# A Mamba-2 mixer with an int4 FFN: the last unit's transposes on TensorE, and part of the second norm on ScalarE

## Chip, core and metric

The kernel runs on one core of a Trainium2 chip. The metric is the device time of one execution in microseconds (us), taken as the median of three runs. The engines are TensorE (PE; its weight loads are PEld), VectorE (DVE), ScalarE (ACT), GpSimd (POOL) and SyncE (SP), which issues all DMAs.

## What is computed

The input x has two batches of 512 tokens of 512 numbers, 1024 rows in all. The kernel computes two residual steps, each with a norm before and one after:

```python
x = x + layernorm(mixer(layernorm(x)))
x = x + layernorm(ffn(layernorm(x)))
# mixer, per head (64 heads of 64, 8 groups with their own B and C of 128):
#   gate, x, B, C, dt = in_proj(h); x, B, C = silu(conv4(x, B, C))
#   state = state * exp(dt * A) + dt * x (outer) B;  y = state . C + D * x
#   out = out_proj(rmsnorm_of_the_group(y) * norm_weight * silu(gate))
# ffn: (silu(h @ Wg) * (h @ Wu)) @ Wd, with int4 weights and a scale per 128 columns
```

## The kernel before

**Units and chunks.** The mixer runs over 16 units, one for each group and batch (unit = 2 x group + batch; the last is unit 15, group 7 of the second batch), and in each unit over four chunks of 128 tokens. The code is written out in program order: each engine's block has a loop `body(g)` over `steps(g)`, and semaphores alone couple the engines. While the chunks of one unit run, PE also computes the ten projection tiles of the next unit (`project`, `SLOTS`), ACT and DVE their convolution and gate. In the last unit there is no next one, so only the chunk work is left.

**One chunk.** Step c of a unit handles chunk c and prepares chunk c+1. On DVE: the sum of PE's in-chunk product with the skip term (L1483), the state's share (L1489, L1492), the new state (L1498, L1501), then for the next chunk `operands`: x, which was stored to DRAM and comes back in 32x32 blocks into `land`, is transposed within the blocks (L1449) so that tokens lie on partitions, and multiplied by dt (L1452). `matrix` masks the product of B and C (L1464) and multiplies it into the decays (L1467), `state_operand` transposes B (L1458). Then `gather_out` adds the output product of the chunk before to `oacc` (L1440).

On PE a step has the sum of squares of the chunk before (L658), the in-chunk product (L697, once the decays are masked), the state's product (L705), the state's update (L714), B times C for the next chunk (L682) and `out_project` of the chunk before: twelve products of 128x512, since every 32-bit operand is split into a high and a low half (L587 to L589). On ACT: the eight differences (L906) and the exponential (L912) of the next chunk's decays, the square of y (L980), the high half of z (L994). On POOL: y times gate (L1182), the halving sums of the squares (L1187, L1190), the weighted x and the decayed state (L1157, L1160), the skip term D * x of the next chunk (L1144), the low half of z (L1196), which `out_project` waits for.

**The second norm.** In group 7, whose sums complete `oacc`, the FFN's input is made tile by tile (tile t = 128 tokens; tiles 0 to 3 are the first batch) in steps behind the chunk that completed it. Part 0 is the mixer's output norm statistics (L1285 to L1291, with POOL's power L1113), part 1 the residual (`add_input`, L1550) and its statistics, part 2 the norm into `xin` (L1296), part 3 the transpose on PE (`transpose_x2`, L739), the copy as high half on ACT (L1007) and the difference as low half on DVE (L1570):

```python
if last_group(g):
    for p in (3, 2):
        for t in tiles_in_part(p, [b * NC + c - 1]):
            x2_part(p, t)
```

Tile t has part 2 two steps and part 3 three steps after its chunk. So the steps of unit 15 and the one before them carry both parts of tiles 0 to 3. The FFN starts with parts for the first batch alone; its evictions stand behind the tail of the norm in DVE's queue. Its products are L772 and L773.

**Memory.** `dt_tab` is in PSUM bank 4. Banks 0 to 2 serve the projections; in the last unit bank 1 takes `out_project` and bank 2 the transposed tiles 0 to 3, and bank 0 is unused.

The numbers of the lines below are those that the profile names.

## Time and profile before

| | |
|---|---|
| median of three runs | 1040.61 us (1039.24 to 1040.97) |
| the profiled execution, and its span | 1040.53 us, 1038.6 us |
| busy share of the span | PE 95%, DVE 86%, POOL 70%, ACT 65% |
| chain of waits, by engine | PE 83%, DVE 8%, POOL 4% |
| matmul rows L587 to L589 in that chain | 19% each |

The busy shares are means over the whole span; the page's 40 slices of 26 us tell its stages apart. The last unit runs from about 814 to 849 us. A row's duration reaches from its start to its end, and rows of one engine overlap a little, so the time that an instruction holds its engine is read from one start to the next.

### The profile page before, as it was taken

What the parts mean: (1) busy time and instruction counts of PE and PEld (TensorE: products, weight loads), DVE (VectorE), ACT (ScalarE), POOL (GpSimd) and SP (SyncE); (2) the same over time, 40 slices, a digit from 0 to 9 for tenths busy, and PEclk for the clock granted to TensorE, in tenths of its full rate; (3) what the DMA queues carried; (4) which work ended last, traced back from release to release, by engine and by line L of the source; (5) the groups of instructions that cost most, each with busy time, mean ns of one, the idle gap of its engine ahead of it and who ended that gap; (6) DMA issues with size and microseconds to landing.
All of it is one profiled execution on the core that took longest, in us unless ns stands there. A gap on an engine that the chain in (4) does not pass through costs nothing.

```text
span 1038.6 us, 17553 instructions
## 1 busy us (share of the span) xinstructions
PE 990.3 (95%) x5256; PEld 802.6 (77%) x5256; DVE 888.4 (86%) x1376; ACT 673.4 (65%) x1269; POOL 725.2 (70%) x681
## 2 busy tenths in 40 slices
PE   5899999999999999999999999999999778999994
PEld 4678888888888888888888888888888656777883
DVE  6879898989888888888888979798989998888887
ACT  3767676766767676757675767666755636787753
POOL 4357676777677767767776677576764865999996
PEclk9999999999999999999999999999999988999998
DMA  6256746564655556656655574657455621222212
GB/s 233 81 130 177 185 121 160 144 161 125 148 153 139 137 144 170 143 132 159 165 135 129 160 171 131 131 154 177 124 119 142 135 82 32 71 64 78 71 52 81
DMA packets 291869, 136.28 MB, mean 131 GB/s; under 512 B 169792, under 2 KB 260032, under 8 KB 291776
## 3 DMA queue, kind: packets, MB, share of 16 engines
q1 hardware_dynamic: 291776, 135.17, 50.4%
q8 instruction: 43, 0.70, 0.3%
q14 instruction: 50, 0.41, 0.1%
HBM read 111.52 MB, written 23.59 MB: 130 GB/s over the span
## 4 chain that ended last, share of the span: by engine, by line
PE 83%; DVE 8%; POOL 4%; issue 2%; ACT 1%; DMA 1%; SPq 0%; DVEq 0%; POOLq 0%; ACTq 0%
PE pair L587 19%; PE pair L589 19%; PE pair L588 19%; PE pair L697 6%; PE pair L772 5%; PE pair L773 5%; PE pair L705 5%; PE pair L714 4%; POOL xin L1264 3%; PE pair L682 1%; DVE ln_st L1285 1%; POOL d_acc L1264 1%; DVE acc L1318 1%; PE pair L658 1%; DVE oacc L1550 1%
## 5 line engine op out<-in xcount | busy, mean ns | idle before, releaser
L587 PE MATMUL pair<-xT_hi,w_hi 128*128 128x512 f32 x640 | 255.9, 400 | 4.0 <-DVE xc L1339 4.0
L589 PE MATMUL pair<-xT_hi,w_lo 128*128 128x512 f32 x640 | 250.4, 391 | 0.0
L588 PE MATMUL pair<-xT_lo,w_hi 128*128 128x512 f32 x640 | 250.1, 391 | 0.0
L1318 DVE SCALAR_TENSOR_TENSOR acc<-pair,par,acc 128x511 f32<-128x511 f32 (+2 forms) x288 | 213.8, 747 | 22.9 <-ACT acc L872 15.8
L906 ACT ACTIVATE cumb<-cumb,tab 128x128 f32<-128x128 f32 x512 | 155.9, 390 | 0.4 <-DMA cumb<-cum_dram 0.4
L1182 POOL TENSOR_TENSOR zbuf<-ybuf,gate 128x512 f32<-128x512 f32 x64 | 83.1, 1299 | 102.5 <-DVE ybuf L1492 94.9
L587 PEld LDWEIGHTS pair<-xT_hi,w_hi 128*128 128x128 f32 x640 | 120.7, 189 | 28.2 <-issue 5.1
L589 PEld LDWEIGHTS pair<-xT_hi,w_lo 128*128 128x128 f32 x640 | 120.5, 188 | 25.9
L588 PEld LDWEIGHTS pair<-xT_lo,w_hi 128*128 128x128 f32 x640 | 120.8, 189 | 23.5
L872 ACT ACTIVATE acc<-pair,par 128x512 f32<-128x512 f32 x96 | 74.5, 776 | 60.9 <-PE pair L589 55.8
L1196 POOL TENSOR_TENSOR z_lo<-zbuf,z_hi 128x512 fp32r<-128x512 f32 x64 | 83.4, 1303 | 40.8 <-ACT z_hi L994 40.7
L587 PE MATMUL pair<-wo_hi,z_hi 128*128 128x512 f32 x256 | 102.1, 399 | 1.5 <-issue 1.4
L589 PE MATMUL pair<-wo_hi,z_lo 128*128 128x512 f32 x256 | 100.1, 391 | 0.0
L588 PE MATMUL pair<-wo_lo,z_hi 128*128 128x512 f32 x256 | 99.9, 390 | 0.0
L994 ACT ACTIVATE z_hi<-zbuf 128x512 fp32r<-128x512 f32 x64 | 40.4, 632 | 90.6 <-PE pair L589 89.0
L884 ACT ACTIVATE pair<-acc 128x512 f32<-128x512 f32 x93 | 55.2, 593 | 61.8 <-DVE acc L1318 60.0
L772 PE MATMUL pair<-xT_hi,f_hi 128*128 128x512 f32 x224 | 91.0, 406 | 2.7 <-DVE f_g L1593 2.5
L1118 POOL TENSOR_TENSOR w_lo<-w_raw,w_hi 128x512 fp32r<-128x512 f32 x72 | 91.2, 1289 | 0.0
L773 PE MATMUL pair<-xT_lo,f_hi 128*128 128x512 f32 x224 | 88.8, 396 | 0.0
L1467 DVE TENSOR_TENSOR cumb<-cumb,pair 128x1024 f32<-128x1024 f32 x64 | 78.2, 1222 | 6.7
L1339 DVE SCALAR_TENSOR_TENSOR xc<-pair,acc 128x512 f32<-128x512 f32 x93 | 63.4, 682 | 12.9 <-ACT pair L884 10.7
L1166 POOL TENSOR_TENSOR rms<-rms,mhalf 128x1 f32<-128x1 f32 x64 | 35.2, 550 | 55.4 <-DVE rms L1430 55.4
(156 smaller groups left out, 2215.8 us busy)
## 6 DMA issues: line engine op xcount, KB each, us to landing
cumb<-cum_dram SPq DMA_DIRECT2D x64, 512.0 KB, 6.4
xs_dram<-xc SPq DMA_DIRECT2D x80, 256.0 KB, 3.7
w_raw<-in_win SPq DMA_DIRECT2D x72, 256.0 KB, 3.2
land<-xs_dram SPq DMA_DIRECT2D x256, 64.0 KB, 2.9
ecum<-ecum_dram SPq DMA_DIRECT2D x96, 128.0 KB, 3.9
wo_raw<-in_wo SPq DMA_DIRECT2D x30, 256.0 KB, 4.1
f_q<-in_gu_q SPq DMA_DIRECT2D x14, 512.0 KB, 3.5
f_q<-in_dn_q SPq DMA_DIRECT2D x14, 256.0 KB, 2.6
```

Source lines behind the costliest of these rows:

```text
L587: nc.tensor.matmul(o, l_hi, r_hi, start=first, stop=False)
L588: nc.tensor.matmul(o, l_hi, r_lo, start=False, stop=False)
L589: return nc.tensor.matmul(o, l_lo, r_hi, start=False, stop=final)
L772: nc.tensor.matmul(o, f_hi[:, i % 2, w], xT_hi[:, k, s], start=True, stop=False)
L773: last = nc.tensor.matmul(o, f_hi[:, i % 2, w], xT_lo[:, k, s], start=False, stop=True)
L872: nc.scalar.activation(acc[:, k % 2, :], bank[BANKS[n]][:], ACT.Identity, scale=par[:, u // NB, p0 + TAPS - 1:p0 + TAPS], bias=par[:, u // ...
L906: last = nc.scalar.activation(cumb[:, c % 2, h, :], cumb[:, c % 2, h, :], ACT.Relu, scale=-1.0, bias=tab[:, u, CUM, c, h:h + 1])
L1118: nc.gpsimd.tensor_tensor(w_lo[:, n, :, :].rearrange("p k c -> p (k c)"), src, w_hi[:, n, :, :].rearrange("p k c -> p (k c)").bitcast(F32) ...
L1182: nc.gpsimd.tensor_tensor(zbuf[:], ybuf[:], gate[:, b, :, c * Q:(c + 1) * Q], ALU.mult).then_inc(z_done, 1)
L1196: nc.gpsimd.tensor_tensor(z_lo[:], zbuf[:], z_hi[:].bitcast(F32), ALU.subtract).then_inc(z_lo_done, 1)
L1318: last = nc.vector.scalar_tensor_tensor(out=acc[:, k % 2, d:L], in0=bank[BANKS[n]][:, 0:L - d], scalar=par[:, u // NB, p0 + TAPS - 1 - d:p ...
L1467: nc.vector.tensor_tensor(cumb[:, c % 2, :, :], cumb[:, c % 2, :, :], smask.unsqueeze(1).broadcast_to([P, HG, Q]), ALU.mult).then_inc(m_do ...
```

## The change

Four things move, all for unit 15 and for tiles 0 to 3 of the second norm:

- x of chunks 1 to 3 is transposed by PE out of the conv tile into bank 0 (`transpose_chunk`), and B of chunks 1 and 2 into a free quarter of the bank of B times C. DVE's dt product reads the PSUM bank, with dt copied to SBUF (`dt_last`) a unit earlier, and DVE copies B. The loads of their blocks go.
- The skip term of chunks 1 to 3 is made by ACT in four pieces, not by POOL.
- The norm of tiles 0 to 3 is made by ACT with a scale and a shift; DVE computes the shift alone (`shift_high`).
- Their low half: PE writes the tile with plain products by the identity, adds the negated high half behind `out_project` (`take_high_x2`), and ACT copies the rest.

```diff
+
+        def by_pe(u, c):
+
+            return u == NU - 1 and c > 0
...
-                        load_x_blocks(u, c + 2, q + 2, 0)
-                        if c + 2 < NC - 1:
+                        if not by_pe(u, c + 2):
+                            load_x_blocks(u, c + 2, q + 2, 0)
+                        if c + 2 < NC - 1 and not by_pe(u, c + 2):
                             load_x_blocks(u, c + 2, q + 2, 1)
...
-                            load_x_blocks(u + 1, 1, q + 2, 0)
-                            load_x_blocks(u + 1, 1, q + 2, 1)
+                            if not by_pe(u + 1, 1):
+                                load_x_blocks(u + 1, 1, q + 2, 0)
+                                load_x_blocks(u + 1, 1, q + 2, 1)
...
+                if by_pe(u, c) and c < NC - 1:
+                    nc.tensor.transpose(B_S[:, 3 * Q:4 * Q], xc[:, b, 0, s], ident)
                 nc.tensor.matmul(B_S[:, 0:Q], xc[:, b, 0, s], xc[:, b, 1, s], start=True, stop=True).then_inc(st_done, 1)
...
+            def transpose_chunk(b, c, u, q):
+
+                s = slice(c * Q, (c + 1) * Q)
+                pe.wait_ge(xc_done, (NU - 1) * NTILE + ALL_CONV)
+                pe.wait_ge(xdt_done, q)
+                for k in range(CT):
+                    last = nc.tensor.transpose(bank[0][:, k * P:(k + 1) * P], xc[:, b, 2 + k, s], ident)
+                last.then_inc(xpe_done, 1)
...
                     if not first:
                         sum_squares(q - 1)
+                    if c < NC - 1 and by_pe(u, c + 1):
+                        transpose_chunk(b, c + 1, u, q + 1)
...
                     if not first:
                         out_project(g if b or c else g - 1, q - 1, u * (NC - 1) + min(c + 1, NC - 1))
+                    if last_group(g):
+                        for t in tiles_in_part(3, [b * NC + c - 1]):
+                            take_high_x2(t)
...
+                    o, x_part = x2_bank(t)[:, k * P:(k + 1) * P], xin[:, t % 4, k * P:(k + 1) * P]
+                    if t < NC:
+                        last = nc.tensor.matmul(o, x_part, ident, start=k == 0, stop=k == KT - 1)
+                    else:
+                        last = nc.tensor.transpose(o, x_part, ident)
                 last.then_inc(x2tp, 1)
+
+            def take_high_x2(t):
+
+                pe.wait_ge(minus_done, 1)
+                pe.wait_ge(xt_hi_done, NT + t + 1)
+                nc.tensor.matmul(x2_bank(t)[:], minus[:], xT_hi[:, :, t * P:(t + 1) * P], start=False, stop=True,
+                                 skip_group_check=True).then_inc(x2_less, 1)
...
+                    if nxt and by_pe(nxt[2], nxt[1]):
+                        skip_term(*nxt, q + 1)
+                    if last_group(g):
+                        for t in tiles_in_part(3, [b * NC + c - 1]):
+                            low_x2(t)
+                        for t in tiles_in_part(2, [b * NC + c - 1]):
+                            if t < NC:
+                                norm_x2(t)
+                    if u == NU - 2 and c == 0:
+                        nc.scalar.activation(minus[:], ident, ACT.Copy, scale=-1.0).then_inc(minus_done, 1)
...
+            def skip_term(b, c, u, q):
+
+                act.wait_ge(sq_done, q)
+                act.wait_ge(z_done, q)
+                for k in range(CT):
+                    last = nc.scalar.activation(ybuf[:, k, :], xc[:, b, 2 + k, c * Q:(c + 1) * Q], ACT.Copy,
+                                                scale=par[:, u // NB, PD + k:PD + k + 1])
+                last.then_inc(dx_done, 1)
+
+            def norm_x2(t):
+
+                k = NT + 2 * t + 1
+                act.wait_ge(x2_shift, t + 1)
+                act.wait_ge(s_xin[t % 4], 16)
+                nc.scalar.activation(xin[:, t % 4, :], oacc[:, t, :], ACT.Identity, scale=ln_rs[:, k:k + 1],
+                                     bias=ln_ve[:, k:k + 1]).then_inc(x2n_done, 1)
+
+            def low_x2(t):
+
+                act.wait_ge(x2_less, t + 1)
+                nc.scalar.activation(xT_lo[:, :, t * P:(t + 1) * P], x2_bank(t)[:].rearrange("p (k i) -> p k i", k=KT),
+                                     ACT.Copy).then_inc(xt_lo_done, 1)
...
                         state_terms(*nxt, q + 1)
-                        skip_term(*nxt, q + 1)
+                        if not by_pe(nxt[2], nxt[1]):
+                            skip_term(*nxt, q + 1)
...
                 nd = u * (NC - 1) + c
-                dve.wait_ge(s_land[0], (q + 1) * 64)
                 wait(dve, yd_done, q)
                 wait(dve, xw_done, nd)
-                nc.vector.transpose(xdt[:].rearrange("p h d -> p (h d)"), land[:, 0:CT, :].rearrange("p k i -> p (k i)")
-                                    ).then_inc(xt_done, 1)
-                dve.wait_ge(xt_done, q + 1)
-                nc.vector.tensor_tensor(xdt[:], xdt[:], dt_tab[:, u, c, :].unsqueeze(2).broadcast_to([P, HG, HD]), ALU.mult
+                if by_pe(u, c):
+                    dve.wait_ge(dt_copied, 1)
+                    dve.wait_ge(xpe_done, c)
+                    x_tok = bank[0][:].rearrange("p (h d) -> p h d", h=HG)
+                else:
+                    dve.wait_ge(s_land[0], (q + 1) * 64)
+                    x_tok = xdt[:]
+                    nc.vector.transpose(xdt[:].rearrange("p h d -> p (h d)"), land[:, 0:CT, :].rearrange("p k i -> p (k i)")
+                                        ).then_inc(xt_done, 1)
+                    dve.wait_ge(xt_done, q + 1)
+                table = dt_last[:, c, :] if by_pe(u, c) else dt_tab[:, u, c, :]
+                nc.vector.tensor_tensor(xdt[:], x_tok, table.unsqueeze(2).broadcast_to([P, HG, HD]), ALU.mult
                                         ).then_inc(xdt_done, 1)
...
+            def state_operand_by_pe(c, u, q):
+
+                dve.wait_ge(st_done, q + 1)
+                dve.wait_ge(dh_done, u * (NC - 1) + c)
+                nc.vector.tensor_copy(btok[:], B_S[:, 3 * Q:4 * Q]).then_inc(bt_done, 1)
...
                     if nxt:
                         operands(*nxt, q + 1)
+                    if nxt and c < NC - 2 and by_pe(u, c + 1):
+                        state_operand_by_pe(c + 1, u, q + 1)
                     if nxt and c < NC - 1:
                         matrix(*nxt, q + 1)
-                        if c < NC - 2:
+                        if c < NC - 2 and not by_pe(u, c + 1):
                             state_operand(*nxt, q + 1)
                     if first:
                         dve.wait_ge(s_scr, 32)
+                    if u == NU - 2 and c == 0:
+                        nc.vector.tensor_copy(dt_last[:], dt_tab[:, NU - 1, :, :]).then_inc(dt_copied, 1)
...
                         for p in (3, 2):
                             for t in tiles_in_part(p, [b * NC + c - 1]):
-                                x2_part(p, t)
+                                if t >= NC:
+                                    x2_part(p, t)
+                                elif p == 2:
+                                    shift_high(t)
                     if not first:
                         gather_out(g if b or c else g - 1, (b * NC + c - 1) % NT, q - 1)
...
+            def shift_high(t):
+
+                k = NT + 2 * t + 1
+                dve.wait_ge(rstd, k + 1)
+                nc.vector.scalar_tensor_tensor(out=ln_ve[:, k:k + 1], in0=ln_mv[:, k, 0:1], scalar=-1.0, in1=ln_rs[:, k:k + 1],
+                                               op0=ALU.mult, op1=ALU.mult).then_inc(x2_shift, 1)
+
             def x2_part(p, t):
 
                 if p == 2:
+                    dve.wait_ge(x2n_done, t)
                     normalize(NT + 2 * t + 1, xin[:, t % 4, :], oacc[:, t, :]).then_inc(x2n_done, 1)
```

DVE in the step of chunk 1, before: from the state to the mean square.

```order
L1501 TENSOR_TENSOR hst<-pair,hdec 128x512
L1449 STREAM_TRANSPOSE xdt<-land 128x512
L1452 TENSOR_TENSOR xdt<-xdt,pair 128x512
L1464 TENSOR_TENSOR pair<-pair,con 128x128
L1467 TENSOR_TENSOR cumb<-cumb,pair 128x1024
L1458 STREAM_TRANSPOSE btok<-land 128x128
L1570 TENSOR_TENSOR xT_lo<-pair,xT_hi 128x4x128
L1296 TENSOR_SCALAR xin<-oacc,ln_mv,ln_rs 128x512
L1440 SCALAR_TENSOR_TENSOR oacc<-pair,rms,oacc 128x512
L1550 SCALAR_TENSOR_TENSOR oacc<-oacc,ln_rs,xin 128x512
L1430 TENSOR_SCALAR rms<-pair 128x1
```

The same stretch of DVE after the change (L1529 is the dt product, L1541 the copy of B, L1657 the shift).

```order
L1584 TENSOR_TENSOR hst<-pair,hdec 128x512
L1529 TENSOR_TENSOR xdt<-pair,dt_last 128x512
L1541 COPY btok<-pair 128x128
L1547 TENSOR_TENSOR pair<-pair,con 128x128
L1550 TENSOR_TENSOR cumb<-cumb,pair 128x1024
L1657 SCALAR_TENSOR_TENSOR ln_ve<-ln_mv,ln_rs 128x1
L1510 SCALAR_TENSOR_TENSOR oacc<-pair,rms,oacc 128x512
L1640 SCALAR_TENSOR_TENSOR oacc<-oacc,ln_rs,xin 128x512
L1500 TENSOR_SCALAR rms<-pair 128x1
```

The transpose of x, the low half and the norm are gone; the copy of B stands ahead of the mask, the shift behind the masked product.

PE in the same step, before: from the sum of squares of chunk 0 to the first row of `out_project`.

```order
L658 MATMUL pair<-con,ysq 128x1
L697 MATMUL pair<-cumb,xdt 64x128 x8
L705 MATMUL pair<-xc,hst 128x128 x4
L714 MATMUL pair<-xw,btok 128x512
L682 MATMUL pair<-xc 128x128
L739 MATMUL pair<-con,xin 128x128 x4
L587 MATMUL pair<-wo_hi,z_hi 128x512
```

PE after the change, from the negated high half of tile 0 (L776) on; L705 is now the transpose of x, L693 that of B, L767 the tile of the second norm.

```order
L776 MATMUL pair<-xT_hi,minus 128x512
L668 MATMUL pair<-con,ysq 128x1
L705 MATMUL pair<-con,xc 128x128 x4
L720 MATMUL pair<-cumb,xdt 64x128 x8
L728 MATMUL pair<-xc,hst 128x128 x4
L737 MATMUL pair<-xw,btok 128x512
L693 MATMUL pair<-con,xc 128x128
L694 MATMUL pair<-xc 128x128
L767 MATMUL pair<-con,xin 128x128 x4
L597 MATMUL pair<-wo_hi,z_hi 128x512
```

Two sets of transposes came in, L705 ahead of the in-chunk product and L693 ahead of B times C; the product L776 stands behind the output product of the step before.

ACT before, from the square of chunk 1 to that of chunk 2.

```order
L980 ACTIVATE ysq<-ybuf 128x512
L1007 ACTIVATE xT_hi<-pair 128x4x128
L994 ACTIVATE z_hi<-zbuf 128x512
L906 ACTIVATE cumb<-cumb,tab 128x128 x8
L912 ACTIVATE cumb<-cumb 128x1024
L980 ACTIVATE ysq<-ybuf 128x512
```

ACT after the change, the same stretch (L1056 skip term, L1071 low half, L1065 norm, L942 differences).

```order
L1016 ACTIVATE ysq<-ybuf 128x512
L1076 ACTIVATE xT_hi<-pair 128x4x128
L1030 ACTIVATE z_hi<-zbuf 128x512
L1056 ACTIVATE ybuf<-xc,par 128x128 x4
L1071 ACTIVATE xT_lo<-pair 128x4x128
L1065 ACTIVATE xin<-oacc,ln_ve,ln_rs 128x512
L942 ACTIVATE cumb<-cumb,tab 128x128 x8
L948 ACTIVATE cumb<-cumb 128x1024
L1016 ACTIVATE ysq<-ybuf 128x512
```

Six instructions now stand between the high half of z (L1030) and the differences of chunk 3.

## Rows read from the trace of the kernel before

**Rows 1.** The page, slices of the span: one digit per slice, tenths.

```profile
PEclk9999999999999999999999999999999988999998
```

**Rows 2.** Stretches: length, then busy (xcount) of each engine, PEclk, DMA.

```profile
823.10:833.30 10.20, 7.81 (x48) 5.69 (x49) 9.92 (x22) 5.25 (x12) 9.29 (x12) 1.00 0.73 201
833.30:843.50 10.20, 7.48 (x42) 6.26 (x40) 9.92 (x21) 2.69 (x4) 6.22 (x8) 0.75 0.25 79
...
855.00:860.00 5.00, 1.57 (x8) 0.72 (x7) 4.83 (x14) 2.73 (x4) 1.71 (x3) 0.88 0.00 0
860.00:865.00 5.00, 4.55 (x11) 3.58 (x12) 4.27 (x7) 1.73 (x3) 1.60 (x2) 0.50 0.00 0
```

**Rows 3.** Groups by line on DVE, 809.5 to 843.6: busy us, mean ns | idle.

```profile
L1296 DVE TENSOR_SCALAR xin<-oacc,ln_mv,ln_rs 128x512 f32<-128x512 f32 x4 | 3.6, 898 | 0.0
...
L1449 DVE STREAM_TRANSPOSE xdt<-land 128x512 f32<-128x512 f32 x3 | 2.1, 700 | 0.0
...
L1570 DVE TENSOR_TENSOR xT_lo<-pair,xT_hi 128x512 fp32r<-128x512 f32 x3 | 2.0, 662 | 0.0
...
L1458 DVE STREAM_TRANSPOSE btok<-land 128x128 f32<-128x128 f32 x3 | 0.9, 304 | 0.0
L1464 DVE TENSOR_TENSOR pair<-pair,con 128x128 f32<-128x128 f32 x3 | 0.9, 293 | 0.0
...
L1291 DVE TENSOR_SCALAR ln_ve<-ln_mv 128x1 f32<-128x1 f32 x8 | 1.1, 145 | 0.0
```

**Rows 4.** Timeline of DVE from chunk 2's first sum: start us, us, row.

```profile
833.27 0.69 DVE L1483 TENSOR_TENSOR ybuf<-pair,ybuf 128x512 f32<-128x512 f32 x1
...
837.62 1.22 DVE L1467 TENSOR_TENSOR cumb<-cumb,pair 128x1024 f32<-128x1024 f32 x1
838.75 0.68 DVE L1570 TENSOR_TENSOR xT_lo<-pair,xT_hi 128x512 fp32r<-128x512 f32 x1
839.36 1.10 DVE L1296 TENSOR_SCALAR xin<-oacc,ln_mv,ln_rs 128x512 f32<-128x512 f32 x1
840.38 0.74 DVE L1440 SCALAR_TENSOR_TENSOR oacc<-pair,rms,oacc 128x512 f32<-128x512 f32 x1
...
843.50 0.69 DVE L1483 TENSOR_TENSOR ybuf<-pair,ybuf 128x512 f32<-128x512 f32 x1
...
844.90 0.69 DVE L1492 TENSOR_TENSOR ybuf<-ybuf,pair 128x512 f32<-128x512 f32 x1
...
853.64 0.74 DVE L1440 SCALAR_TENSOR_TENSOR oacc<-pair,rms,oacc 128x512 f32<-128x512 f32 x1
```

**Rows 5.** Timeline of PE, chunk 1's turn, chunk 3, FFN: start us, us, row.

```profile
818.67 0.38 PE L658 MATMUL pair<-con,ysq 128*128 128x1 f32 x2 [2.52 <-POOL ysq L1190]
...
820.00 1.16 PE L705 MATMUL pair<-xc,hst 128*128 128x128 f32 x8
...
822.08 0.60 PE L739 MATMUL pair<-con,xin 128*128 128x128 f32 x4
823.64 0.47 PE L587 MATMUL pair<-wo_hi,z_hi 128*128 128x512 f32 x1 [0.96 <-issue]
...
826.25 0.39 PE L589 MATMUL pair<-wo_hi,z_lo 128*128 128x512 f32 x1
...
840.80 2.08 PE L705 MATMUL pair<-xc,hst 128*128 128x128 f32 x8
...
860.45 0.80 PE L772 MATMUL pair<-xT_hi,f_hi 128*128 128x512 f32 x1 [2.10 <-DVE f_g L1593]
```

**Rows 6.** The page, groups of ACT by line.

```profile
L906 ACT ACTIVATE cumb<-cumb,tab 128x128 f32<-128x128 f32 x512 | 155.9, 390 | 0.4 <-DMA cumb<-cum_dram 0.4
...
L872 ACT ACTIVATE acc<-pair,par 128x512 f32<-128x512 f32 x96 | 74.5, 776 | 60.9 <-PE pair L589 55.8
...
L994 ACT ACTIVATE z_hi<-zbuf 128x512 fp32r<-128x512 f32 x64 | 40.4, 632 | 90.6 <-PE pair L589 89.0
```

**Rows 7.** Timeline of POOL, the last low half of z.

```profile
848.21 1.27 POOL L1196 TENSOR_TENSOR z_lo<-zbuf,z_hi 128x512 fp32r<-128x512 f32 x1
```

8 lines of the change are left out of this document (5 added, 3 removed).

## The prediction, made before the result was known

> **What bounds the kernel now.** I read four views in this order: the page's slices, the busy time of each engine by stretch, the groups by line on VectorE (DVE), and the timelines of DVE, TensorE (PE) and the others around the last unit. The slices show PE at its full clock but for the last slice and one dip, four fifths through [rows 1]. There the last unit runs: no projection is left to fill PE, and only its four chunks 0 to 3 go from engine to engine. The stretches say who sets their pace. From one chunk's first DVE instruction to the next chunk's, DVE is busy 9.92 of 10.20 us, PE 7.5 to 7.8, POOL 6.2 to 9.3, ScalarE (ACT) 2.7 to 5.3 [rows 2]. DVE's rows follow each other without a gap through chunk 2 [rows 4]. So in this unit the time is the sum of DVE's instructions, and one taken off DVE shortens it until another engine is late.
>
> **The change, part by part.**
>
> *Off DVE.* The turn of chunk 2 lasts from 833.27 to 843.50, 10.23 us. In it the low half of a normalised tile holds DVE from 838.75 to 839.36, 0.61 us, the second norm from 839.36 to 840.38, 1.02 [rows 4], and the block transpose, whose successor waits for its end, 0.70 [rows 3]. All three go. In the whole unit before chunk 3's first sum there are three transposes, three low halves and four norms. By their groups [rows 3], a row overlapping its successor by 0.08 us where nothing is waited for (838.75 + 0.68 against 839.36 [rows 4]): transposes 2.1; low halves 2.0 - 0.24 = 1.75; norms 3.6 - 0.32 = 3.3. Sum 7.15.
>
> *Onto DVE.* Four products on 128x1 for the shift. The nearest row is L1291, 145 ns [rows 3], about 0.1 from start to start: 0.4. The transpose of B becomes a copy out of PSUM ahead of the mask: 304 ns against 293 for the row that reads the same 128x128 from PSUM [rows 3], nothing. The product with dt reads x from PSUM and dt from SBUF instead of the other way round: nothing. So DVE alone loses 7.15 - 0.4 = 6.75 us up to chunk 3's first sum, and its turn in chunk 2 falls from 10.23 to 10.23 - 2.33 + 0.1 = 8.0.
>
> *Onto PE.* A turn of PE, as chunk 1 shows it, goes from the sum of squares (818.67) to the transposes of the second norm (822.08), 3.41 us, four transposes 0.36, then the output product from 823.64 to 826.25 and 0.23 more, 2.84 [rows 5]: 6.6 us. The change adds four transposes of x (0.36; four take 0.60 with their latency), one of B (0.1), writes the second norm's four as plain fp32 products, which the 8-for-4 row shows at 1.16 against 0.60 (+0.56), and one product with minus the identity (0.3, a 128x512 row is 0.4): +1.3, so 7.9 us, and about 8.5 with 0.1 for each of six more waits. Cover: PE waits at the head of each turn now. That cover is used up: at 7.9 PE is level with DVE's 8.0 and costs nothing, at 8.5 it makes DVE wait 0.5 us at its gather in two turns, 1.1 in all. Queued behind the gather are the residual, the statistics and the next chunk's sum, so such a wait is on the path.
>
> The row for four transposes says 0.15 us each with latency [rows 5]. The Trainium skill ("TensorE: Matmul & The Clock Gate", Part 4: PE-mode transpose) gives about 275 ns for one within a kernel; by that price, an estimate, the five new ones are 1.4 us, PE's turn about 8.9, and 2 us of the gain would go, 1036.0 in all. I keep the row, which is the same operation at the same place.
>
> *Onto ACT.* The skip term in four pieces: 390 ns each, 155.9/512 = 0.30 from start to start [rows 6], 1.2 us. The norm with scale and bias lies between 0.63 (L994, plain) and 0.78 (L872, both from a table) [rows 6]; I take 0.6 to 0.7 in the stream. The low half is a plain copy of that size, 0.55. They stand behind the high half of z, which waits for the output product, and ahead of the next chunk's eight differences and exponential. From the product's end to the finished exponential: 0.55 + 1.2 + 0.55 + 0.65 + 2.4 + 1.06 = 6.4 us. DVE starts its gather at that end and wants the exponential for the masked product, which is the last 1.22 of its turn but for the shift (837.62 [rows 4]): 8.0 - 1.2 - 0.1 = 6.7 us later. Slack 0.3: hidden, but barely; without the cover every tenth is paid in two turns.
>
> *Off POOL and SP.* POOL drops one 128x512 product in three chunks ahead of the low half of z, so that half is earlier and no output product waits for it. SP drops the loads of chunks 1 to 3; the queue behind them (decays, first FFN weights, the residual's tiles) moves earlier. Both worth nothing on the path beyond not being late. The copies of dt and of minus the identity lie a unit earlier, under PE's projections: nothing.
>
> *The tail.* From the last sum (844.90 + 0.69 = 845.59) DVE reaches the last gather at 853.64, 8.05 us later [rows 4]. The chain that it must follow is shorter: z's low half ends at 848.21 + 1.27 = 849.48 [rows 7], the output product takes 2.84 + 0.2 to be seen, 7.0 us after the sum. With one more low half (0.6) and a wait for ACT's copy gone from DVE, the gather comes at that 7.0: 1.0 us gained. Behind it nothing changes: the first FFN eviction on DVE still follows the last statistics, PE waits for it (2.10 us before 860.45 [rows 5]), and the FFN shifts as a whole.
>
> *Sum.* At best 6.75 + 1.0 = 7.8 us; with PE at 8.5 a turn 6.7; with PE and ACT both a little late 4. I take 6.5, near the middle case, since each hand-off between engines that is new here costs something that no row shows. The profiled execution took 1040.53 us, 0.08 under the median of the three runs, so 1040.5 - 6.5 = 1034.0 us, 4 to 7.8 us of gain giving 1032.7 to 1036.5.
>
> **Rivals.**
>
> *Another engine sets the turn.* ACT or PE, not DVE, ends last in chunks 1 to 3. For it: slacks of 0.3 and about 0. Against it: both have idle time to begin with [rows 2]. If ACT's chain is 0.6 to 1.0 longer than its slack in two turns and PE costs its 1.1, the gain is 3.5 to 5: about 1036.5.
>
> *The FFN's start gets its clock back.* From 860 to 865 the granted clock is 0.50, the 1.2 GHz level, after 5 us in which PE was busy 1.57 [rows 2]. Five us at half speed lose 2.5; if the shift avoids that, the time is 1031.5. Against it: the same waits stand before it.
>
> *No change.* DVE's time becomes waiting somewhere the rows don't show, or the FFN's start hangs on a load: within 2.1 us (0.2%, about what a measurement of this kernel tells from nothing). Against it: DVE's tail is what PE waits for at 860.45.
>
> *Slower: PE drops to 1.2 GHz in the chunks.* Between 833 and 843 the granted clock already averages 0.75 [rows 2]; the four state products of chunk 3 take 2.08 instead of 1.16 us [rows 5]. PE is now as long as DVE, so a low clock is no longer hidden. A whole turn at the low level costs nearly double its 7.9, some 6.5 more: one such turn eats the gain, two end at about 1040.5 - 6.5 + 13 = 1047. It decides from more than one turn on. Against it: PE is busier in these turns than before, and as it was, the turn of chunk 1 ran at 1.00 throughout [rows 2]. The Trainium skill (same page and part) says that transposes do not count as PE being busy in the same way, which would speak for this rival; most of PE's added time here is plain products.
>
> **How the numbers follow.** Forecast (gain 5.5 to 7.8) 0.58; another engine sets the turn 0.24; the FFN's clock comes back 0.08; no change 0.06; slower 0.04. Faster by over 0.2%: 0.58 + 0.24 + 0.08 = 0.90; within 0.06; slower 0.04. The range leaves out the last two and the far edge of the second and third: 1031.2 to 1037.2.
>
> **What would show it.** Right: chunk to chunk on DVE about 8 to 8.5 us, DVE's first FFN eviction near 853, FFN rows as long as before. Each step: no block transpose or low half in chunks 1 to 3 on DVE; ACT's pieces 0.3 us each; waits of DVE at the gather under 0.6; PE's turn 7.9 to 8.5 us at a granted clock of 1.0. Wrong: the mask on DVE waiting for ACT's exponential, the gather waiting a microsecond or more for PE, or long products between 815 and 845.

## The result, and the profile after

The changed kernel takes 1037.01 us (median of seven runs, 1036.88 to 1037.57) against 1040.61; the ratio is 0.9968, 95% interval [0.9958, 0.9978]. The medians differ by 3.6 us, where 6.5 were forecast; the ratio and its interval stand for 3.3 us, 2.3 to 4.4. The profiled execution took 1036.88 us, its span is 1035.0.

Two profiled executions can't be subtracted from end to end here. Up to the masked product of chunk 0 in unit 15, which the change does not touch, before takes 808.21 us and after 807.16, and the same changed kernel in a second profile 808.50. The difference arises at the start: at the very first masked product (64.66 before, 63.60 after) it is there whole, and from there to unit 15 it stays the same. In the two profiles of the changed kernel DVE's wait for a tile of x there ends at 7.60 and at 8.45. So every stretch below starts at the masked product of chunk 0 in unit 15. **A** is from there to the start of chunk 3's first sum, **B** from the end of chunk 3's last sum to the start of the last gather, **D** from DVE's first FFN eviction to the end of the span. In the two profiles of the changed kernel A is 31.50 and 31.52, B 9.21 and 9.20, D 178.93 and 177.80. Two kernels below that leave A's code alone have 31.65 and 31.68 there, so in A a difference of two tenths tells nothing.

| | before | after | forecast |
|---|---|---|---|
| A, turns of chunks 0 to 2 | 35.29 | 31.50 | 35.29 - 6.75 = 28.54 |
| B, tail | 8.05 | 9.21 | 7.0 |
| last gather to first FFN eviction | 6.02 | 6.10 | as before |
| D, FFN and the rest | 178.94 | 178.93 | as before |

A won 3.8 instead of 6.75 and B lost 1.2 instead of winning 1.0. Together the change gained 2.6 us, and the other 1.05 us between the two profiles lie at the start. The page's slices show the dip of [rows 1] in one slice instead of two.

```profile
PEclk9999999999999999999999999999999998999998
```

The stretches to set beside [rows 2]: the turns of chunks 0, 1 and 2 by DVE's first sums, the tail B, and the FFN's start. Columns as there.

```profile
813.05:820.41 7.36, 5.74 (x37) 4.44 (x36) 7.22 (x17) 5.97 (x16) 7.26 (x9) 0.86 0.59 157
820.41:830.13 9.72, 9.72 (x65) 7.99 (x64) 8.83 (x19) 6.55 (x15) 8.10 (x10) 0.93 0.47 135
830.13:838.66 8.53, 8.22 (x59) 6.68 (x58) 8.29 (x18) 7.92 (x18) 5.36 (x7) 1.00 0.01 3
840.76:849.97 9.21, 6.59 (x24) 4.67 (x23) 5.00 (x12) 3.78 (x6) 5.94 (x7) 0.81 0.38 134
...
856.40:861.40 5.00, 4.53 (x11) 3.57 (x12) 4.29 (x7) 1.75 (x3) 1.59 (x2) 0.50 0.00 0
```

The turns last 7.36, 9.72 and 8.53 us. In the second PE is busy throughout at a mean clock of 0.93 and DVE is idle for 0.9; in the tail the clock is 0.81. The FFN's start is at 0.50, the 1.2 GHz level, just as in the last line of [rows 2].

The groups of DVE from 806 to 839 (busy us, mean ns), to set beside [rows 3]:

```profile
L1640 DVE SCALAR_TENSOR_TENSOR oacc<-oacc,ln_rs,xin 128x512 f32<-128x512 f32 x4 | 5.0, 1259 | 0.0
...
L1510 DVE SCALAR_TENSOR_TENSOR oacc<-pair,rms,oacc 128x512 f32<-128x512 f32 x4 | 3.0, 741 | 0.0
...
L1657 DVE SCALAR_TENSOR_TENSOR ln_ve<-ln_mv,ln_rs 128x1 f32<-128x1 f32 x4 | 1.2, 304 | 0.0
...
L1541 DVE COPY btok<-pair 128x128 f32<-128x128 f32 x2 | 0.6, 281 | 0.0
```

L1296, L1449 and L1570 are gone from this stretch as forecast, and the copy of B costs its 281 ns. But the residual (L1640) has a mean of 1259 ns; before, the same row (L1550) took 740 to 870 in these turns. And the shift takes 304 ns in the mean, where the forecast took 145 from L1291. The timeline says which of them, beside [rows 4]:

```profile
817.32 1.37 DVE L1640 SCALAR_TENSOR_TENSOR oacc<-oacc,ln_rs,xin 128x512 f32<-128x512 f32 x1
...
821.75 0.70 DVE L1572 TENSOR_TENSOR pair<-pair,ecum 128x512 f32<-128x512 f32 x1 [0.65 <-PE pair L728]
...
826.09 0.78 DVE L1657 SCALAR_TENSOR_TENSOR ln_ve<-ln_mv,ln_rs 128x1 f32<-128x1 f32 x1
826.80 0.74 DVE L1510 SCALAR_TENSOR_TENSOR oacc<-pair,rms,oacc 128x512 f32<-128x512 f32 x1
...
835.62 1.33 DVE L1640 SCALAR_TENSOR_TENSOR oacc<-oacc,ln_rs,xin 128x512 f32<-128x512 f32 x1
...
849.97 0.75 DVE L1510 SCALAR_TENSOR_TENSOR oacc<-pair,rms,oacc 128x512 f32<-128x512 f32 x1 [1.75 <-PE pair L599]
```

And POOL at the same times:

```profile
817.10 1.04 POOL L1226 TENSOR_TENSOR xw<-xdt,tab 128x512 f32<-128x512 f32 x1
818.11 1.49 POOL L1229 TENSOR_TENSOR hdec<-hst,tab 128x512 f32<-128x512 f32 x1
...
825.81 1.05 POOL L1226 TENSOR_TENSOR xw<-xdt,tab 128x512 f32<-128x512 f32 x1
...
835.12 1.28 POOL L1266 TENSOR_TENSOR z_lo<-zbuf,z_hi 128x512 fp32r<-128x512 f32 x1
```

The shift on 128x1 starts at 826.09 and ends at 826.87, which is where POOL's product for the state ends (825.81 + 1.05). The residual starts at 817.32 inside POOL's xw, which ends at 818.14, and ends 0.55 us later; the POOL row behind it takes 1.49 instead of 1.05. The one at 835.62 outlasts POOL's low half (to 836.40) by 0.55. The gather at 826.80, with one operand in PSUM, stands beside POOL too and keeps its 0.74. The rows that stretch have two operands in SBUF. The Trainium skill ("SBUF — State Buffer", section "Who interferes with whom") states this as a rule: a DVE instruction with two SBUF inputs contends with a GpSimd instruction that reads SBUF, and so do those forms of tensor_scalar that run in a two-port mode, each blocking the other for a whole instruction. These rows agree with it.

On PE, beside [rows 5]:

```profile
817.20 0.38 PE L668 MATMUL pair<-con,ysq 128*128 128x1 f32 x2 [1.62 <-POOL ysq L1259]
...
818.00 1.71 PE L720 MATMUL pair<-cumb,xdt 128*64 128x128 f32 x16
819.64 2.08 PE L728 MATMUL pair<-xc,hst 128*128 128x128 f32 x8
...
844.07 0.38 PE L668 MATMUL pair<-con,ysq 128*128 128x1 f32 x2 [1.54 <-POOL ysq L1259]
...
846.51 0.63 PE L597 MATMUL pair<-wo_hi,z_hi 128*128 128x512 f32 x1
...
856.87 0.80 PE L808 MATMUL pair<-xT_hi,f_hi 128*128 128x512 f32 x1 [2.10 <-DVE f_g L1691]
```

After 1.62 us without work the in-chunk product takes 1.71 us and the state's product 2.08; a turn later these rows are at 1.09 and 1.16. From 818.7 to 821.5 the granted clock is 0.50. DVE waits 0.65 for the second row (821.75). After 1.54 us without work most rows of the last output product take 0.63 instead of 0.39, again at 0.50, and DVE waits 1.75 at its last gather (849.97 above). In the kernel before PE waited 1.08 us at that place, and those rows took 0.40. The length of one wait does not decide it, though: ahead of chunk 1's turn the kernel before waited even longer, 2.52 us, and the state's product behind it ran at 1.16 [rows 5].

POOL is late in the tail as well:

```profile
840.83 1.51 POOL L1251 TENSOR_TENSOR zbuf<-ybuf,gate 128x512 f32<-128x512 f32 x1 [0.57 <-DVE ybuf L1575]
842.30 1.17 POOL L1256 TENSOR_TENSOR ysq<-ysq 128x256 f32<-128x256 f32 x1
```

These rows took 1.30 and 0.73 in the kernel before. Now DVE's norm (840.67 to 841.21) and its residual (842.08 to 842.89) lie beside them, as the low half that held these two back is gone from DVE. The low half of z ends 4.49 us after the last sum instead of 3.89.

### The profile page after: what moved, and what is told of

Read it like the earlier page. It is cut to its first block, busy times and chain, and to the rows that moved or that the text cites. A ratio compares the mean times of both kernels' runs of the same rounds, so it can differ in the third digit from the quotient of the medians.

```text
span 1035.0 us, 17623 instructions
## 1 busy us (share of the span) xinstructions
PE 993.2 (96%) x5290; PEld 805.9 (78%) x5290; DVE 883.1 (85%) x1370; ACT 682.2 (66%) x1290; POOL 723.2 (70%) x678
## 4 chain that ended last, share of the span: by engine, by line
PE 87%; DVE 8%; issue 2%; ACT 1%; POOL 1%; DMA 0%; SPq 0%; DVEq 0%; POOLq 0%; ACTq 0%
PE pair L597 19%; PE pair L599 18%; PE pair L598 18%; PE pair L720 6%; PE pair L808 5%; PE pair L809 5%; PE pair L728 5%; PE pair L737 4%; PE pair L827 2%; PE pair L828 2%; DVE acc L1388 2%; PE pair L694 1%; DVE ln_st L1355 1%; PE pair L668 1%; DMA oacc<-in_x 0%
## 5 line engine op out<-in xcount | busy, mean ns | idle before, releaser
L942 ACT ACTIVATE cumb<-cumb,tab 128x128 f32<-128x128 f32 x512 | 156.0, 390 | 0.0
L597 PEld LDWEIGHTS pair<-xT_hi,w_hi 128*128 128x128 f32 x640 | 120.4, 188 | 28.4 <-issue 5.5
L1030 ACT ACTIVATE z_hi<-zbuf 128x512 fp32r<-128x512 f32 x64 | 40.5, 633 | 92.3 <-PE pair L599 90.4
L1550 DVE TENSOR_TENSOR cumb<-cumb,pair 128x1024 f32<-128x1024 f32 x64 | 78.2, 1222 | 6.6
```

The costliest lines, as they stand in the source:

```text
L597: nc.tensor.matmul(o, l_hi, r_hi, start=first, stop=False)
L942: last = nc.scalar.activation(cumb[:, c % 2, h, :], cumb[:, c % 2, h, :], ACT.Relu, scale=-1.0, bias=tab[:, u, CUM, c, h:h + 1])
L1550: nc.vector.tensor_tensor(cumb[:, c % 2, :, :], cumb[:, c % 2, :, :], smask.unsqueeze(1).broadcast_to([P, HG, Q]), ALU.mult).then_inc(m_do ...
```

## The experiments

Theory 1: VectorE's rows with two SBUF operands wait for GpSimd; a row taken away hands that wait to the next. Theory 2: PE idles at the head of a turn and in the tail, falls to 1.2 GHz, and since PE and DVE are now level this is on the path. Rival to both: some part of the change is worthless because ScalarE's chain, or DVE's own rows, set the pace.

| kernel | time | ratio, 95% interval | A | B | D |
|---|---|---|---|---|---|
| changed, again | 1037.17 | 0.9971 [0.9960, 0.9983] | 31.52 | 9.20 | 177.80 |
| fill_chunk1 | 1037.71 | 0.9973 [0.9961, 0.9985] | 31.44 | 9.82 | 177.69 |
| fill_tail | 1035.09 | 0.9952 [0.9937, 0.9966] | 31.65 | 7.67 | 177.96 |
| fill_ffn | 1036.20 | 0.9963 [0.9950, 0.9976] | 31.68 | 9.20 | 177.63 |
| fill_all | 1034.80 | 0.9945 [0.9929, 0.9962] | 31.42 | 7.66 | 177.60 |
| one_input | 1034.29 | 0.9941 [0.9924, 0.9957] | 30.60 | 7.21 | 178.84 |
| best_a | 1032.33 | 0.9922 [0.9908, 0.9935] | 28.40 | 7.20 | 177.61 |
| best_b | 1031.00 | 0.9910 [0.9897, 0.9924] | 28.41 | 7.25 | 177.67 |
| norm_on_dve | 1037.05 | 0.9971 [0.9958, 0.9983] | 31.98 | 9.21 | 177.72 |
| norm_best | 1034.42 | 0.9942 [0.9929, 0.9956] | 31.74 | 7.21 | 177.70 |
| skip_on_pool | 1037.90 | 0.9973 [0.9963, 0.9983] | 32.38 | 9.04 | 179.08 |
| xb_only | 1039.13 | 0.9987 [0.9978, 0.9996] | 34.45 | 7.91 | 179.03 |
| zlo_small (one run) | 1036.41 | | 30.34 | 8.67 | 178.62 |
| before_ffn | 1040.05 | 0.9995 [0.9986, 1.0005] | 35.29 | 8.05 | 177.92 |

All ratios are against the kernel before. The start up to chunk 0's masked product took between 807.04 and 808.90 us in these profiles, without a pattern, so a median alone tells about a microsecond.

**The changed kernel again** (`after_again`, no edit).

> The changed kernel itself, next to the others on one chip. What is asked: how far its start-up varies (from the start to the masked product of the last unit's chunk 0, 807.16 us in its first profile and 807.4 to 808.9 in the seven experiments so far), and whether the stretch from there to the end (227.84) repeats. If the start-up is chance, the median stays within 0.7 us of 1037.0 and the stretch is 227.8 within 0.3, but for the FFN's low-clock spell, which took 1.2 us less in some of the experiments; if the changed kernel starts earlier by itself, 807.2 comes again.

Median 1037.17; the start was 1.34 us later and the FFN's low-clock spell 1.1 shorter. So the start is chance, and A and B repeat to 0.02. Against the runs of the kernel before that were taken beside it (median 1040.14) the gain is 3.0 us.

**Products to keep PE awake in chunk 1's turn** (`fill_chunk1`).

```diff
+                    if u == NU - 1 and c == 1:
+                        fill(5)
                     if not first:
                         sum_squares(q - 1)
...
+            def fill(n):
+                for _ in range(n):
+                    nc.tensor.matmul(B_DT[:], wo_hi[:, 1, 0, 0:P], wo_hi[:, 1, 1, :], start=True, stop=True)
```

> The changed kernel with five extra 128x512 products on TensorE, into a PSUM bank that is idle there, ahead of the sum of squares in the turn of chunk 1, where TensorE sat idle for 1.62 us (815.4 to 817.2). Low-clock theory: that idle stretch is why the rows behind it ran at the 1.2 GHz level; L720 goes back from 1.71 to 1.09 us, L728 from 2.08 to 1.16, VectorE's wait of 0.65 us behind L728 goes, and the time falls by 0.5 to 0.7 us (1036.3 to 1036.5). Rival, VectorE alone sets the pace and the clock there is covered: the rows of TensorE get shorter but the time stays within 0.2 us. Rival, the idle stretch is not the cause: L720 and L728 stay at 1.7 and 2.1.

PE behind the five products (first row):

```profile
816.85 1.32 PE L702 MATMUL pair<-wo_hi 128*128 128x512 f32 x5
...
819.52 1.09 PE L727 MATMUL pair<-cumb,xdt 128*64 128x128 f32 x16
820.54 1.16 PE L735 MATMUL pair<-xc,hst 128*128 128x128 f32 x8
```

The rows fell to 1.09 and 1.16, the wait of 0.65 went, and the stretch from masked product to masked product in that turn fell from 9.50 to 8.77. A did not fall: chunk 2's shift now starts 0.06 us behind POOL's low half (835.58 to 836.85) and waits for its end, which costs 0.5 us more in that turn than the residual's wait there did; another 0.2 went in the turn ahead of unit 15, which the fillers do not touch.

```profile
835.64 1.22 DVE L1664 SCALAR_TENSOR_TENSOR ln_ve<-ln_mv,ln_rs 128x1 f32<-128x1 f32 x1
836.79 0.74 DVE L1517 SCALAR_TENSOR_TENSOR oacc<-pair,rms,oacc 128x512 f32<-128x512 f32 x1
837.45 0.73 DVE L1647 SCALAR_TENSOR_TENSOR oacc<-oacc,ln_rs,xin 128x512 f32<-128x512 f32 x1
```

B grew by 0.6, as PE idled 1.47 and 1.54 us in the tail and eleven of the twelve rows of the last output product were slow. So filling the wait takes the low clock away, and curing it in this place alone is worth nothing: 1037.71, where 1036.3 to 1036.5 were expected. The first rival had forecast no gain, but for another reason, since DVE's wait for PE did go. Whether the transposes that the change puts ahead of these rows have a share in the low clock, no run separates.

**The same in the tail** (`fill_tail`).

```diff
             groups(body)
+            fill(6)
             sum_squares(NU * NC - 1)
             transpose_x2(NC)
+            fill(2)
             out_project(...)
```

> The changed kernel with six extra 128x512 products on TensorE ahead of the last sum of squares and two ahead of the last output product, where TensorE sat idle for 0.68 and 1.54 us (841.4 to 844.1). Low-clock theory: the rows of the last output product go back from 0.63 to 0.39 us each, the product ends 1.5 us earlier, and from VectorE's last sum (840.76) to its last gather (849.97) it takes about 7.6 us instead of 9.21; the time falls by 1.3 to 1.6 us (1035.4 to 1035.7). Rival, the low half of z on GpSimd (ends at 845.25) sets the tail and the clock only fills the wait: under 0.4 us. If the products delay the sum of squares, up to 0.4 of the gain goes.

```profile
846.89 0.47 PE L597 MATMUL pair<-wo_hi,z_hi 128*128 128x512 f32 x1
847.20 0.40 PE L598 MATMUL pair<-wo_lo,z_hi 128*128 128x512 f32 x1
```

The output product runs at 0.39 to 0.47 a row, and DVE's wait at the last gather falls to 0.17. B is 7.67 instead of 9.21. The clock theory holds in the tail; the forecast of 7.0 is still missed by 0.7. That rest is POOL's: its two rows take 1.51 and 1.19 here too, and the low half of z ends 4.52 us after the last sum, 0.63 later than in the kernel before.

**The same at the FFN's start** (`fill_ffn`, and `before_ffn` with the same lines in the kernel before).

```diff
                 hidden(p, 0)
+                if p == 0:
+                    pe.wait_ge(ms_done, NU * NC)
+                    fill_ffn(6)
...
+                    if (p, m, k) == (0, 1, 1):
+                        fill_ffn(9)
```

> The changed kernel with extra 128x512 products on TensorE at the start of the first FFN part (six behind its first hidden tiles, nine behind the first product of the next), where TensorE waited 1.44 and 2.10 us and the rows from 856.87 to about 862 then ran at 0.63 us instead of 0.39, as in the kernel before. Low-clock theory: that spell goes, about 5 us at half speed, and since the FFN is bound by TensorE from there on the time falls by 1.5 to 2.5 us (1034.5 to 1035.5). Rival, the FFN's start is set by the evictions on VectorE and ScalarE: rows get shorter, time within 0.4 us. If the fillers run into the products that are ready, a loss of up to 1 us.

> The kernel before with the extra products at the FFN's start alone. Its low-clock spell there is as long as the changed kernel's (11 rows of 0.63 us), so the products should bring 1.0 to 1.3 us: 1039.0 to 1039.5, and the stretch from the FFN's first eviction on VectorE to the end 177.6 instead of 178.94. Rival, the spell comes from what the change does: no difference, 1040.3.

```profile
855.31 2.24 PE L803 MATMUL pair<-xT_hi,f_hi 128*128 128x512 f32 x9
...
857.90 0.39 PE L816 MATMUL pair<-xT_lo,f_hi 128*128 128x512 f32 x1
```

Behind the nine products the rows take 0.39 instead of 0.63, the low clock is gone. What that is worth stays under what I expected (1.5 to 2.5; in the kernel before 1.0 to 1.3): D is 177.63 with the fillers, but without them it lies anywhere from 177.7 to 179.1 in the table, as the spell is long or short (twelve rows of 0.63 in the changed kernel's first profile, five in its second). So the fillers hold D at its low end, 0.1 to 1.4 us, and the medians of `before_ffn` (1040.05 against 1040.62) tell no difference. The spell is there with and without the change.

**No DVE row with two SBUF operands beside POOL** (`one_input`): in unit 15 ScalarE copies the residual's tile into PSUM bank 4, which is idle there, and DVE adds it from the bank; the shift takes one of its factors as a per-partition scalar.

```diff
+                nc.scalar.activation(B_DT[:], xin[:, t % 4, :], ACT.Copy).then_inc(res_done, 1)
...
-                                               in1=xin[:, t % 4, :], op0=ALU.mult, op1=ALU.add)
+                                               in1=B_DT[:] if from_psum else xin[:, t % 4, :], op0=...)
...
-                nc.vector.scalar_tensor_tensor(out=ln_ve[:, k:k + 1], in0=ln_mv[:, k, 0:1], scalar=-1.0, in1=ln_rs...)
+                nc.vector.tensor_scalar(ln_ve[:, k:k + 1], ln_mv[:, k, 0:1], ln_rs[:, k:k + 1], -1.0, ...)
```

> The changed kernel with no VectorE row of two SBUF inputs beside GpSimd in the last unit's turns: ScalarE copies the residual's tile into an idle PSUM bank ahead of the high half of z (four copies, about 0.63 us each), VectorE adds it from there, and the shift is a product with a per-partition scalar in place of one of two tensors. Contention theory: the four residual rows (1.39, 1.37, 0.95 and 1.33 us) all come down to about 0.74 and the shift of 0.78 to 0.15, 2.7 us of VectorE's rows; the time falls by 1.2 to 2.7 us (1034.3 to 1035.8), the lower end if TensorE's turn of 7.8 us and its low-clock spell take over. Rival, the rows are longer for another reason (their place in the turn, the write to SBUF): they stay over 1.2 us, and the time is the same or up to 1 us worse from ScalarE's copies.

```profile
817.26 0.21 DVE L1671 TENSOR_SCALAR ln_ve<-ln_mv,ln_rs 128x1 f32<-128x1 f32 x1
...
818.04 0.74 DVE L1654 SCALAR_TENSOR_TENSOR oacc<-oacc,ln_rs,pair 128x512 f32<-128x512 f32 x1
...
836.00 0.74 DVE L1654 SCALAR_TENSOR_TENSOR oacc<-oacc,ln_rs,pair 128x512 f32<-128x512 f32 x1
```

POOL's xw runs from 817.77 to 818.81 beside them, and the residual still takes 0.74, the shift 0.21 or less. The rows do what theory 1 says; the residual of the turn ahead of unit 15, which this edit leaves as it was, stays at 1.35. The time is at the lower end, but not by the expected way: A fell by only 0.9, since in chunk 1's turn DVE now waits 0.91 for PE at the low clock and 0.71 at the gather. The larger part came in the tail, B 7.21: there POOL's halving sum takes 0.73 instead of 1.17, as the residual now comes behind it (842.91), PE idles 1.01 us instead of 1.54, and its rows stay at 0.40.

```profile
843.44 0.38 PE L669 MATMUL pair<-con,ysq 128*128 128x1 f32 x2 [1.01 <-POOL ysq L1270]
...
845.26 0.40 PE L600 MATMUL pair<-wo_hi,z_lo 128*128 128x512 f32 x1
```

**GpSimd's low half made small** (`zlo_small`, one run): in four turns it leaves out all but one column of z's low half.

```diff
-                    nc.gpsimd.tensor_tensor(z_lo[:], zbuf[:], z_hi[:].bitcast(F32), ALU.subtract)
+                    k_, i_ = (1, 1) if isinstance(q, int) and NU * NC - NC - 2 < q < NU * NC - 1 else (CT, Q)
+                    nc.gpsimd.tensor_tensor(z_lo[:, 0:k_, 0:i_], zbuf[:, 0:k_, 0:i_], ...)
```

> The changed kernel in which GpSimd computes z's low half on 128x1 instead of 128x512 in the last turn before the last unit and in the last unit's first three turns (it leaves out that low half of z there). Contention theory: the residual rows that stood beside that product come down to 0.74 us (that of chunk 2's turn, 1.33 in the changed kernel, and that of the turn before the last unit, 1.39, where it isn't the shift that waits), while the one that stood beside the products for the state (1.37) stays over 1.3, and the shift beside those stays at 0.8 to 1.0. Rival, the row's place in the turn is the cause: all stay.

```profile
819.01 1.36 DVE L1642 SCALAR_TENSOR_TENSOR oacc<-oacc,ln_rs,xin 128x512 f32<-128x512 f32 x1
...
827.03 0.80 DVE L1659 SCALAR_TENSOR_TENSOR ln_ve<-ln_mv,ln_rs 128x1 f32<-128x1 f32 x1
...
836.56 0.74 DVE L1642 SCALAR_TENSOR_TENSOR oacc<-oacc,ln_rs,xin 128x512 f32<-128x512 f32 x1
```

It is as theory 1 says. Beside the products for the state the residual keeps 1.36 and the shift 0.80, beside the cut product it falls from 1.33 to 0.74. In the turn before unit 15 it is 0.74 too, but there the shift took 1.00, so that row tells nothing.

**Parts undone.** The norm back on DVE (`norm_on_dve`), the norm and its low half (`xb_only`), the skip term back on POOL (`skip_on_pool`):

```diff
-                        for t in tiles_in_part(2, [b * NC + c - 1]):
-                            if t < NC:
-                                norm_x2(t)
...
-                                    shift_high(t)
+                                    x2_part(2, t)
```

> The changed kernel with the second norm of the first batch's tiles back on VectorE, ahead of the gather; the rest of the change stays. Contention theory: the norm stands beside GpSimd's products again and takes the stretch itself (1.1 to 1.3 us for some), while the residual rows go back from 1.3 to 0.74 or 0.87; so the norms' move was worth far less than their own rows, and undoing it costs 0.8 to 1.8 us (1037.8 to 1038.8). Rival, each row counts with its own duration as the forecast had it: 3.3 us of norms less 0.4 of shifts, 1039.9.

`xb_only` takes out these as well, and PE transposes the tile of the second norm as it did before:

```diff
-                        for t in tiles_in_part(3, [b * NC + c - 1]):
-                            take_high_x2(t)
...
-                        for t in tiles_in_part(3, [b * NC + c - 1]):
-                            low_x2(t)
...
-                                if t >= NC:
-                                    x2_part(p, t)
-                                elif p == 2:
-                                    shift_high(t)
+                                x2_part(p, t)
```

> The changed kernel with the second norm and its low halves back on VectorE as in the kernel before, so that only x, B and the skip term are moved. Against the kernel with only the norm back it prices the low halves, against the kernel before the transposes. By the forecast's rows: 1.75 for the low halves and 2.1 for the transposes, so the stretch from the masked product of chunk 0 to the FFN's first eviction is 49.3 + 1.75 = 51.0 us (before 51.45 with a tail 1.2 us shorter): about 1038.5. Contention theory: the low half's row has two operands in PSUM and SBUF and pushes the norm and the residual past GpSimd's products, so it is worth more or less than its own row by up to 0.6 per turn; 1037.5 to 1039.5.

And `skip_on_pool`:

```diff
-                    if nxt and by_pe(nxt[2], nxt[1]):
-                        skip_term(*nxt, q + 1)
...
-                        if not by_pe(nxt[2], nxt[1]):
-                            skip_term(*nxt, q + 1)
+                        skip_term(*nxt, q + 1)
```

> The changed kernel with the skip term back on GpSimd (one 128x512 product in each of three turns, ahead of the low half of z); the rest of the change stays. Forecast: its place is worth nothing, within 0.3 us of the changed kernel (1036.7 to 1037.3), since ScalarE's chain is not waited for and the low half still comes in time. Contention theory: GpSimd reads SBUF for 1.05 us more in each turn, so the residual rows stay stretched (1.3) and the statistics' neighbours may be next; 0 to 1 us slower. Rival, ScalarE's chain is the hidden bound: 0.5 us or more faster.

The norm in front of the gather, with the norm alone back:

```profile
826.95 1.05 DVE L1363 TENSOR_SCALAR xin<-oacc,ln_mv,ln_rs 128x512 f32<-128x512 f32 x1
827.93 0.74 DVE L1507 SCALAR_TENSOR_TENSOR oacc<-pair,rms,oacc 128x512 f32<-128x512 f32 x1
828.59 0.86 DVE L1637 SCALAR_TENSOR_TENSOR oacc<-oacc,ln_rs,xin 128x512 f32<-128x512 f32 x1
```

With the norm and its low half back:

```profile
818.58 1.21 DVE L1358 TENSOR_SCALAR xin<-oacc,ln_mv,ln_rs 128x512 f32<-128x512 f32 x1
...
828.49 1.43 DVE L1358 TENSOR_SCALAR xin<-oacc,ln_mv,ln_rs 128x512 f32<-128x512 f32 x1
```

With the norm back, it takes the stretch (1.05 for a row that takes 0.54 where POOL is quiet) and the residual is at 0.86 again; A is 31.98 against 31.50, the time the same, below what I had written (1037.8 at least). So the norms' move is worth 0.5 us at most. From there to `xb_only` A rises by 2.5 (the low halves), while B falls from 9.21 to 7.91: the tail's loss came with the low halves' move. From `xb_only` to the kernel before A rises by 0.8: the transposes, 2.1 us of rows, and the skip term's move are worth 0.8 together, because the norms behind them grew from 0.53 and 0.68 to 1.21 and 1.43, while the third fell from 1.10 to 0.84: 1.2 us given back. The skip term back on POOL costs 0.9 in A (0.7 if the turn ahead of unit 15 is left out), which I had priced at nothing: POOL's product of 1.04 us stands beside the next shift. The time, 1037.90 from runs between 1035.67 and 1038.76, does not tell it.

```profile
835.43 0.98 DVE L1654 SCALAR_TENSOR_TENSOR ln_ve<-ln_mv,ln_rs 128x1 f32<-128x1 f32 x1
```

**Both cures together** (`best_a`: one_input with the tile of the turn before unit 15 as well, and the fillers of chunk 1 and the FFN; `best_b`: those of the tail too; `fill_all`: all fillers without the residual's and the shift's cure; `norm_best`: best_b with the norm back on DVE). The other edits are those above, but where the residual's tile lies in bank 4 the fillers write to bank 0.

```diff
+                    if u == NU - 2 and c == NC - 1:
+                        residual(1)
...
-                            add_input(t)
+                            add_input(t, t > 0)
```

> Two cures in one kernel: the residual from PSUM and the shift with one SBUF tensor as in one_input, now for the tile added in the last turn before the last unit too, the five extra products ahead of chunk 1's sum of squares and those at the FFN's start; none in the tail. If the two costs are separate they add up: from one_input's 1034.3, less 0.6 to 0.7 for chunk 1's clock, 1.2 for the FFN's and up to 0.6 for the one more residual, 1031.8 to 1032.5. Rival, TensorE is the bound once VectorE is shorter (in one_input VectorE already waits 1.23 us for the output product in chunk 3): only the FFN's 1.2 is left, 1033.1 or more.

> As best_a, with the extra products of the tail as well (six ahead of the last sum of squares, two ahead of the last output product). In one_input the last output product already ran at 0.39 us a row without them. Low-clock theory: then they are worth nothing, or cost 0.1 to 0.4 us by delaying the sum of squares, against best_a; if the shorter turns bring the spell back in best_a, they win 1 to 1.5 us here.

> The changed kernel with all the extra products on TensorE (chunk 1's turn, the tail, the FFN's start) and the residual and the shift left as they are. Two separate causes: the tail's 1.5 and the FFN's 1.2 us add up, chunk 1's is given back to GpSimd's neighbours as in the run with it alone: 1034.2 to 1035.2, and VectorE's rows beside GpSimd stay at 0.8 to 1.6 us; the way from the masked product of chunk 0 to chunk 3's first sum stays near 31.5 us (best_b 28.4). Rival, the clock is the one cause and contention only fills waits for TensorE: then that way falls to about 29 and the time to 1031 to 1032.

> best_b with the second norm of the first batch's tiles back on VectorE and no shift. In the changed kernel, undoing the norm's move cost nothing (1037.05 against 1037.01). Contention and clock theory: there the residual took over the wait for GpSimd that the norm had, and TensorE's clock hid the rest; with both cured in best_b the norm's move is worth its own rows: three or four norms of 0.5 to 1.3 us, so undoing it costs 2.0 to 3.3 us (1033.0 to 1034.3). Rival, the norm's rows were never on the path: within 0.5 us of best_b's 1031.0.

The turns of chunks 0 to 2, the tail and the FFN's start in best_b:

```profile
812.65:819.43 6.78, 6.78 (x49) 5.50 (x48) 6.64 (x18) 6.27 (x14) 6.68 (x9) 1.00 0.73 187
819.43:827.82 8.39, 8.39 (x61) 6.79 (x60) 8.02 (x20) 7.20 (x18) 7.81 (x10) 1.00 0.55 156
827.82:835.80 7.98, 7.64 (x52) 5.86 (x51) 7.74 (x19) 7.95 (x20) 5.35 (x7) 1.00 0.01 3
837.80:845.10 7.30, 7.30 (x37) 5.88 (x36) 5.02 (x13) 4.27 (x7) 5.55 (x7) 1.00 0.58 207
...
852.00:857.00 5.00, 4.62 (x17) 2.64 (x18) 4.57 (x8) 1.90 (x3) 2.04 (x2) 1.00 0.00 0
```

The turns last 6.78, 8.39 and 7.98 us at a clock of 1.00, A is 28.4: 6.9 us under the kernel before, and 3.1 under the changed one. The cures need each other there: fillers alone win 0.1 in A, the other operands alone 0.9, and the one tile more that best_a and best_b cure is worth 0.6 of the 3.1 (its residual took 1.35 in `one_input`, 0.74 here). Fillers in the tail are worth nothing once the operands are cured (B 7.20 and 7.25); the 1.3 us between the medians of best_a and best_b are, in the two profiles, the start's (807.39 against 808.90). The times of best_a and fill_all lie within what was expected. And the norm's move, worth 0.5 in the changed kernel, is worth 3.3 in A and 3.4 us in time here (norm_best), just over the 2.0 to 3.3 expected. Of these 3.3 some 2.2 are still waits for POOL: the four norms take 1.29, 0.54, 1.05 and 1.47 us in norm_best. They are won because the residual behind them, with one operand in PSUM, does not take the wait over.

## Why the prediction was wrong

**The step that failed first** is the sum of 7.15 us off DVE, "by their groups, a row overlapping its successor by 0.08 us": each row taken off DVE was priced at its duration, and of the rows that stay nothing was said. Measured in A: transposes 2.1 forecast, 0.8 shown (before to `xb_only`, the skip term with them); low halves 1.75, 2.5 shown (`xb_only` to `norm_on_dve`); norms less shift 2.9, 0.5 shown (`norm_on_dve` to after). The rows of [rows 3] held the warning: L1296 had a mean of 898 ns, and 1.10 at 839.36 in [rows 4], while it takes 0.54 where POOL is quiet. The rest was waiting for POOL, and such a wait goes to the next row there with both operands in SBUF: the four residual rows grew from 3.2 us in all to 5.0, one shift by 0.6. These 2.4 and the 0.65 of waiting for PE are the 3.0 that A lacks. That it was this, `one_input` and `zlo_small` show at the rows, and `best_b` and `norm_best` at the sums: with the operands and the clock cured A is 28.4 where 28.54 was forecast, and the norms are worth 3.3.

**The tail** was forecast at -1.0 and came at +1.2. The step "the output product takes 2.84" took a row at the full clock. With PE idle for 1.54 us ahead of it, it ran at 1.2 GHz. `fill_tail` takes 1.5 of the 2.2 us back. The rest of 0.7 is in the term that ends z's low half 3.89 us after the last sum: it measured 4.5, as POOL's rows were now held up beside DVE's. In `one_input` and `best_b`, where the halving sum takes 0.73 and 0.74, 0.2 of it is left.

Two of the signs named for being wrong came: the last gather waited 1.75 us for PE, and long products stand at 818.00 and 819.64. DVE's first FFN eviction came at 856.07, not near 853.

**"Slower: PE drops to 1.2 GHz in the chunks"** had a chance of 0.04 and a price of whole turns. The drop came, for parts of a turn: 0.65 us of waiting in chunk 1 and the tail's 1.5. "PE is busier in these turns than before" was the wrong reason against it: PE was busier over a turn, but its waits at the head of a turn and in the tail stayed, and the cover, DVE being longer, was gone.

**The 0.24 rival**, another engine sets the turn, gave 1036.5 and so the nearest number, by the wrong mechanism: ScalarE was not waited for (its four pieces take 1.26 us as forecast, the exponential is in time), PE's turn of chunk 2 is 7.8 us against 7.9. In these turns PE was waited for only where its clock had fallen. What was late is DVE itself, through POOL. **POOL's product, "worth nothing on the path"**, is worth 0.7 to 0.9 in A by `skip_on_pool`, through the rows beside it. **The FFN's clock** did not come back, and `fill_ffn` puts it at 1.4 us at most, not 2.5.

**What held:** the three kinds of row gone, the copy of B and the dt product as before, transposes at 0.63 for four, the gather's waits under 0.6 in the turns, the FFN shifting as a whole with its low clock. The 275 ns for one transpose that the prediction quotes from the Trainium skill ("TensorE: Matmul & The Clock Gate", Part 4: PE-mode transpose) is what one alone takes here (0.27, L693 at 822.49); four in a row take 0.63 together, so the row was the right price.

Open: how much of the 3.1 us between the changed kernel and best_b belongs to contention and how much to the clock can't be split, since each alone is hidden by the other. Open too is why PE's clock fell behind a wait of 1.62 us in chunk 1 and not behind the 2.52 of the kernel before.
